# Feeding an integer feed-forward part from inside the rope attention's last two units

## The edit

The columns of the feed-forward part and its gate/up weights now share the storage that the attention's columns `kv_hi` and `kv_lo` hold (`share`), so that they can be written before the attention ends. In the attention's last two units:

- ScalarE rounds the gate and up weights of chunk 0, normalises row tiles 0 to 3 and rounds their columns; GpSimd splits the two weight chunks; TensorE turns the four tiles in two pairs between the last projections; VectorE makes the low parts.
- `turn(u + 1)` and `weigh(u + 1)` come earlier on TensorE, `add_up(u + 1)` and `out_low(u)` earlier on VectorE. `round_out` no longer waits for the projection of row tile 3.
- The statistics of row tiles 6 and 7 move from the attention to the start of the feed-forward part.
- In the feed-forward part the h = 0 half of chunk 0 starts without a turn of its own. Row tiles 4 to 7 are turned between the two halves (before, between gate and up of h = 0); tiles 6 and 7 are normalised on ScalarE. `over` is gone and `rnd` has one half.

```diff
@@ Intake @@
-        self.user = [max([s for s in range(t) if bank_of[s] == bank_of[t]], default=-1) for t in range(NT)]
+        self.user = [max([s for s in range(first, t) if bank_of[s] == bank_of[t]], default=first - 1) for t in range(NT)]
+        hi, lo = dest or (st.kv_hi, st.kv_lo)
-        self.xn_done = [sem(f"xn_done{h}") for h in range(HALF)]
+        self.xn_done = [sem(f"xn_done{i}") for i in range(NT // 2)]
...
@@ attention @@
+        if following:
+            early = Intake(st, f"{tag}_early", 1, [st.spare[:, i] for i in range(4)], sco, (0, 1) * 4, dest=following.columns)
@@ attention, tensor @@
                 project(g, 0, 3, 0)
                 weigh(u)
                 project(g, 0, 3, 1)
+                turn(u + 1)
                 project(g, 1, 0, 0)
                 project(g, 1, 1, 0)
-                turn(u + 1)
+                weigh(u + 1)
                 project(g, 1, 2, 0)
-                weigh(u + 1)
                 project(g, 1, 3, 0)
-                for t in range(4):
-                    project(g, 1, t, 1)
+                project(g, 1, 0, 1)
+                eng.wait_ge(sco_drained, SJ * UNITS)
+                early.turn(eng, 0)
+                early.turn(eng, 1)
+                project(g, 1, 1, 1)
+                early.turn(eng, 2)
+                early.turn(eng, 3)
+                project(g, 1, 2, 1)
+                project(g, 1, 3, 1)
                 return
@@ attention, vector @@
-                    else:
+                    elif row < EARLY_STATS:      # EARLY_STATS = 6
                         eng.bn_stats(st.stats[:, row], st.x[:, row]).then_inc(st.stats_done, 1)
...
                 scale_scores(u + 1)
+                add_up(u + 1)
+                out_low(u)
                 add_out(g, 0, 3)
-                out_low(u)
-                add_up(u + 1)
                 scale_rows(eng, st, chain, 1, 0)
                 out_low(u + 1)
-                for t in range(4):
-                    add_out(g, 1, t)
+                add_out(g, 1, 0)
+                early.lower_x(eng, 0)
+                early.lower_x(eng, 1)
+                add_out(g, 1, 1)
+                early.lower_x(eng, 2)
+                early.lower_x(eng, 3)
+                add_out(g, 1, 2)
+                add_out(g, 1, 3)
@@ attention, scalar @@
-                    if i == 0:
-                        g, h = u // 4, u % 4 // 2
-                        done = (g, 0) if h == 1 else (g - 1, 1)
-                        if done[0] >= 0:
-                            eng.wait_ge(proj_full, proj_job["out", *done, 3] + 1)
...
             round_out(u)
             if not tail:
+                following.round_chunk(eng, 0, 0, 0, 0, P)
+                following.round_chunk(eng, 1, 0, 0, 0, P)
                 copy_turned(u + 1)
                 round_out(u + 1)
+                for t in range(4):
+                    early.normalise_late(eng, t)
+                for t in range(4):
+                    early.round_x(eng, t)
@@ attention, gpsimd @@
                 normalise(UNITS - 1)
+                eng.wait_ge(st.rows_scaled, HALF + 1)
+                following.split_chunk(eng, 0, 0, 0, 0, P)
+                following.split_chunk(eng, 1, 0, 0, 0, P)
@@ FfnWeights @@
+    def share(self, hi, lo):
+        flat_hi, flat_lo = (t[:].rearrange("p k t -> p (k t)") for t in (hi, lo))
+        n = KT * TOK
+        self.columns = [flat_hi[:, i * n:(i + 1) * n].rearrange("p (k t) -> p k t", k=KT) for i in range(2)]
+        n = 4 * KT * P
+        self.gu_hi, self.gu_lo = (flat_lo[:, i * n:(i + 1) * n].rearrange("p (a b k n) -> p a b k n", a=2, b=2, k=KT)
+                                  for i in range(2))
@@ int_ffn @@
-            chain.step(eng.tensor_scalar(rnd[:m, h], mag[:m, h], QBITS, ROUND, ALU.min, ALU.add), it)
-            chain.step(eng.scalar_tensor_tensor(over[:m, h], rnd[:m, h], ROUND, mag[:m, h], ALU.subtract, ALU.is_gt), it)
-            return eng.scalar_tensor_tensor(flo[:m, h], rnd[:m, h], ROUND, over[:m, h], ALU.subtract, ALU.subtract)
+            chain.step(eng.tensor_scalar(rnd[:m], mag[:m, h], QBITS, ROUND, ALU.min, ALU.add), it)
+            chain.step(eng.scalar_tensor_tensor(flo[:m, h], rnd[:m], ROUND, mag[:m, h], ALU.subtract, ALU.is_gt), it)
+            return eng.scalar_tensor_tensor(flo[:m, h], rnd[:m], ROUND, flo[:m, h], ALU.subtract, ALU.subtract)
@@ int_ffn, scalar @@
-            weights.round_chunk(eng, 0, 0, 0, 0, P)
-            weights.round_chunk(eng, 1, 0, 0, 0, P)
-            for t in range(4):
-                intake.round_x(eng, t)
             weights.round_chunk(eng, 2, 0, 0, 0, P)
+            intake.normalise_late(eng, 6)
+            intake.normalise_late(eng, 7)
@@ int_ffn, gpsimd @@
-            weights.split_chunk(eng, 0, 0, 0, 0, P)
-            weights.split_chunk(eng, 1, 0, 0, 0, P)
             eng.wait_ge(st.rows_scaled, 4)
             weights.split_chunk(eng, 2, 0, 0, 0, P)
@@ int_ffn, vector @@
-            for t in range(4):
-                intake.normalise(eng, t)
-            for t in range(4):
-                intake.lower_x(eng, t)
+            for t in range(EARLY_STATS, NT):
+                eng.bn_stats(st.stats[:, t], st.x[:, t]).then_inc(st.stats_done, 1)
             scale_rows(eng, st, rows_chain, 1, 1)
-            for t in range(4, NT):
-                intake.normalise(eng, t)
+            intake.normalise(eng, 4)
+            intake.normalise(eng, 5)
@@ int_ffn, tensor @@
-            for t in range(4):
-                intake.turn(eng, t)
             def body(c, sub, m, m_next):
                 split.need(eng, c, 2)
                 for h in range(HALF):
-                    if isinstance(c, int) and c == 0:
-                        eng.wait_ge(intake.x_split, 4 * h + 4)
+                    if isinstance(c, int) and c == 0 and h == 1:
+                        for t in range(4, NT):
+                            intake.turn(eng, t)
+                        eng.wait_ge(intake.x_split, 4)
                     pair_drained.need(eng, c, h + 1 - PAIRS)
                     for i in range(2):
-                        if isinstance(c, int) and c == 0 and h == 0 and i == 1:
-                            for t in range(4, NT):
-                                intake.turn(eng, t)
                         last = split_product(eng, banks[4 * sub + 2 * h + i][:m], [
...
-                             x_cols(st.kv_hi, k, h), x_cols(st.kv_lo, k, h))
+                             x_cols(x_hi, k, h), x_cols(x_lo, k, h))
```

More of the change, by code:

```diff
@@ L94 @@
 LATE_STATS = 5
+EARLY_STATS = 6
 def need(eng, sem, n):
@@ L187, with __init__ @@
 class Intake:
-    def __init__(self, st, tag, stage, xn, banks, bank_of, together=False, ctx_stage=None, ctx_round=0):
+    def __init__(self, st, tag, stage, xn, banks, bank_of, together=False, ctx_stage=None, ctx_round=0,
+                 dest=None, first=0):
         def sem(name):
@@ L196, in __init__ @@
         self.bank = [banks[i] for i in bank_of]
-        self.user = [max([s for s in range(t) if bank_of[s] == bank_of[t]], default=-1) for t in range(NT)]
-        self.x_source = 0 if st.kv_hi.shape[2] == TOK else 1
-        self.hi, self.lo = columns(st.kv_hi, together), columns(st.kv_lo, together)
-        self.xn_done = [sem(f"xn_done{h}") for h in range(HALF)]
+        self.first = first
+        self.user = [max([s for s in range(first, t) if bank_of[s] == bank_of[t]], default=first - 1) for t in range(NT)]
+        hi, lo = dest or (st.kv_hi, st.kv_lo)
+        self.x_source = 0 if hi.shape[2] == TOK else 1
+        self.hi, self.lo = columns(hi, together), columns(lo, together)
+        self.xn_done = [sem(f"xn_done{i}") for i in range(NT // 2)]
         self.turned, self.x_rounded, self.x_split = sem("x_turned"), sem("x_rounded"), sem("x_split")
-        self.ctx_rounded = sem("ctx_rounded")
-        self.ctx_split = [sem(f"ctx_split{i}") for i in range(NT // 2)]
+        if ctx_stage:
+            self.ctx_rounded = sem("ctx_rounded")
+            self.ctx_split = [sem(f"ctx_split{i}") for i in range(NT // 2)]
     def x_dest(self, tile, t):
@@ L220, in normalise @@
         eng.wait_ge(st.rows_scaled, HALF * self.stage + t // 4 + 1)
-        need(eng, self.turned, t - ring + 1)
+        need(eng, self.turned, t - ring + 1 - self.first)
         eng.tensor_scalar(self.xn[t % ring], st.x[:, t], st.agg[:, t, 0:1], st.rstd[:, t:t + 1],
-                          ALU.subtract, ALU.mult).then_inc(self.xn_done[t // 4], 1)
+                          ALU.subtract, ALU.mult).then_inc(self.xn_done[t // 2], 1)
     def normalise_late(self, eng, t):
@@ L227, in normalise_late @@
         eng.wait_ge(st.rows_scaled, HALF * self.stage + t // 4 + 1)
-        need(eng, self.turned, t - ring + 1)
+        need(eng, self.turned, t - ring + 1 - self.first)
         eng.activation(self.xn[t % ring], st.x[:, t], ACT.Identity, bias=st.shift[:, t:t + 1], scale=st.rstd[:, t:t + 1])\
-           .then_inc(self.xn_done[t // 4], 1)
```

(34 more changed lines are left out.)

## The computation

```python
# stage 1: rope attention, 32 query heads, 8 key heads, head size 128
x = x + attention_rope(layernorm(x), ctx) @ wo
# stage 2: integer feed-forward, inner size 1376, ternary weights
xf    = layernorm(x) / 128
gate, up = xf @ w_gate.T, xf @ w_up.T
inter = trunc(clip(silu(gate) * up * 128, -128, 127))
x = x + trunc(clip((inter @ w_down.T) * 128, -128, 127))
# stage 3: attention with q/k norms;  stage 4: int8 fake-quantised feed-forward with gelu
```

## Baseline

| what | value |
|---|---|
| time, median of 3 | 1547.54 us |
| profiled execution: its time, and its span | 1544.8 us, 1543.0 us |
| TensorE (PE) busy | 1480.2 us, 96% |
| VectorE (DVE), ScalarE (ACT), GpSimd (POOL) busy | 62%, 38%, 37% |
| chain that ended last, PE's share | 47%, of it 35% in the attention projections |
| last projection matmul of the attention ends | 579.04 us |
| last statistics of the attention on DVE end | 580.49 us |
| first DVE instruction of the feed-forward part | 581.02 us |
| PE busy, 580 to 585, 585 to 590, 590 to 595 us | 1.88, 3.22, 3.59 of 5.00 us each |
| PE busy from 595 us on | 5.00 of 5.00 us |

### Its profile

The page is one execution under the profiler, slowest core; times in us unless marked ns, Lnnn a source line. Parts: engine busy times, 40 slices in busy tenths (PEclk is TensorE's granted clock), DMA queues, the critical chain, the costliest instruction groups (busy, mean ns, idle before and its releaser), DMA issues.

```text
span 1543.0 us, 28746 instructions
## 1 busy us (share of the span) xinstructions
PE 1480.2 (96%) x11536; PEld 1270.6 (82%) x11536; DVE 957.3 (62%) x1989; ACT 592.0 (38%) x1428; POOL 565.0 (37%) x468
## 2 busy tenths in 40 slices
PE   6899999999999998999899999999999999999986
PEld 5788888888888876887788899888889988888973
DVE  7656666665656667666866556455655645565588
ACT  4312132222213214442355353444435344444556
POOL 4535364444436314652134122222312222231258
PEclk9999999999999999999899999999999999999998
DMA  6101020111102003220102011110201101020201
GB/s 196 42 29 48 22 69 23 47 29 42 42 28 63 7 21 96 62 76 21 42 28 70 1 42 28 28 42 14 57 1 42 29 28 42 8 61 3 79 6 55
DMA packets 84302, 64.45 MB, mean 42 GB/s; under 512 B 7280, under 2 KB 71024, under 8 KB 84176
## 3 DMA queue, kind: packets, MB, share of 16 engines
q1 hardware_dynamic: 83600, 62.47, 14.1%
q10 hardware_dynamic: 576, 0.20, 0.1%
HBM read 60.56 MB, written 2.10 MB: 41 GB/s over the span
## 4 chain that ended last, share of the span: by engine, by line
PE 47%; DVE 2%; POOL 1%; issue 1%; ACT 0%; DVEq 0%; ACTq 0%; POOLq 0%
PE att_proj L70 35%; PE att_att L791 4%; PE att_sco L749 4%; PE att_att L766 2%; PE att_proj L713 1%; PE att_sco L728 1%; POOL ffn_y L471 0%; DVE ffn_top L423 0%; DVE ffn_y L465 0%; POOL x_rows L409 0%; DVE ffn_y L419 0%; PE att_att L237 0%; DVE stats L378 0%; DVE x_rows L1034 0%; ACT ffn_y L430 0%
## 5 line engine op out<-in xcount | busy, mean ns | idle before, releaser
L147 POOL TENSOR_TENSOR att_w_lo<-w_raw,att_w_hi 128x512 fp32r<-128x512 f32 x160 | 203.5, 1296 | 208.8 <-ACT att_w_hi L142 201.4
L1385 POOL TENSOR_TENSOR att_probs<-att_probs,att_total 128x512 f32<-128x512 f32 x64 | 82.8, 1294 | 461.0 <-DVE att_total L1018 344.6
L70 PE MATMUL att_proj<-att_w_hi,kv_hi 128*128 128x256 f32 x768 | 221.4, 288 | 11.0 <-DVE kv_lo L255 11.0
L70 PE MATMUL att_proj<-att_w_lo,kv_hi 128*128 128x256 f32 x768 | 216.7, 282 | 0.0
L70 PE MATMUL att_proj<-att_w_hi,kv_lo 128*128 128x256 f32 x768 | 216.5, 282 | 0.0
L70 PE MATMUL att_proj<-att_w_hi,att_o_hi 128*128 128x512 f32 x512 | 206.2, 403 | 5.1 <-issue 4.6
L70 PE MATMUL att_proj<-kv_hi,att_w_hi 128*128 128x512 f32 x512 | 208.3, 407 | 1.5 <-DVE kv_lo L246 1.5
L1034 DVE TENSOR_TENSOR x_rows<-att_proj,x_rows 128x512 f32<-128x512 f32 x128 | 88.4, 690 | 183.8 <-PE att_proj L70 183.8
L70 PE MATMUL att_proj<-kv_lo,att_w_hi 128*128 128x512 f32 x512 | 202.4, 395 | 0.0
L70 PE MATMUL att_proj<-kv_hi,att_w_lo 128*128 128x512 f32 x512 | 202.3, 395 | 0.0
L70 PE MATMUL att_proj<-att_w_lo,att_o_hi 128*128 128x512 f32 x512 | 201.0, 393 | 0.0
(11 more groups left out here) (166 smaller groups left out, 2854.6 us busy)
## 6 DMA issues: line engine op xcount, KB each, us to landing
w_raw<-in_wq SPq DMA_DIRECT2D x64, 256.0 KB, 3.0
w_raw<-in_wo SPq DMA_DIRECT2D x64, 256.0 KB, 2.8
w_raw<-in_wk SPq DMA_DIRECT2D x16, 256.0 KB, 3.1
w_raw<-in_wv SPq DMA_DIRECT2D x16, 256.0 KB, 3.4
w_raw<-in_gate_t SPq DMA_DIRECT2D x10, 256.0 KB, 2.9
w_raw<-in_up_t SPq DMA_DIRECT2D x10, 256.0 KB, 3.1
w_raw<-in_down_t SPq DMA_DIRECT2D x10, 256.0 KB, 3.0
spare<-in_ctx_t SPq DMA_DIRECT2D x4, 512.0 KB, 6.3
```

Of the source, the lines that this page charges most:

```text
L70: ins = eng.matmul(out, a, b, start=(first and n == 0), stop=(last and n == 3 * len(terms) - 1))
L147: eng.tensor_tensor(self.lo[:, chunk], self.raw[:, n % RAW_SLOTS], raw(self.hi[:, chunk]), ALU.subtract)\
L1385: eng.tensor_tensor(probs[:, u % 2, 0:n], probs[:, u % 2, 0:n], total[:, u % 2, 0:n].unsqueeze(2).broadcast_to([P, n, KL]), ALU.mult)\
```

## On the chip

The edit hardly moved the run time (-0.42%).

The kernel after takes 1540.86 us (median of 5 runs, 1540.28 to 1543.86) where the kernel before took 1547.27 us beside it (5 runs, 1544.31 to 1549.71). The ratio is 0.9958, with a 95% interval of 0.9944 to 0.9971: 6.4 us less, between 4.5 and 8.7.

A forecast was written before the change was run, and what follows sets the result against it. TensorE was taken to bound the kernel nearly everywhere, but not where the change acts; the second half starting at 592.3 and not 598.0 saves 5.7 us, for a forecast of 1542.0 us, range 1539.5 to 1545.2.

The forecast's parts named there:

- The wait in the tail: In the attention's tail, TensorE's 2.75 us wait for unit 30's rounding goes; about 0.9 us of waiting stays, for unit 31's probabilities.
- The early transposes: Sixteen transposes come into the attention's tail on TensorE and take 2.2 us, from 1.11 us for two tiles.
- The change of blocks: Between attention and feed-forward part: last projection ends near 578.5, next block starts near 579.9 us; before, the gap was 8.3.
- The new wait: Between chunk 0's halves: columns of tiles 4 to 7 wait for chunk 1's down weights, near 589; TensorE idle some 4.5 us.
- The clock: Before the change, part of the stretch up to the second half went at reduced clock, 0.76 on average from 585 to 590.
- its other side: Tail turns stall 3 us, clock falls after the new idle stretch (2 us), down load 3 us later: 1549.8 us; slower 0.04.
- The sum: Second half of chunk 0 starts at 592.3 and not 598.0: 5.7 us saved, which nothing later should take back.

## Afterwards

### Why the prediction was right, and where it was not

The forecast was 1542.0 us (1539.5 to 1545.2), faster; the time measured was 1540.86. The mechanism was the one forecast, with one cause told by half, one slip in a sum, and one cost left out. Below, a half is one of the two halves of chunk 0, first row tiles 0 to 3 and then 4 to 7, and the handover is the stretch from unit 31's score products on TensorE to the activation behind the second half.

**The main cause.** TensorE's gap between the attention's last projection and the first gate matmul went from 8.29 us to 1.64 us, because the columns of row tiles 0 to 3 and the first weights were ready. The 16 transposes for that cost 2.10 us in the attention's tail, and the new order of that tail had won 3.01 us first. Later 1.18 us were given back between the first gate matmul and the second half (10.76 us before, 11.94 after), where TensorE now stands for 4.27 us. The sum, -3.01 + 2.10 - 6.65 + 1.18, is the 6.38 us by which the second half starts earlier. Neither piece does it alone: the new order by itself took 1545.99 us where before took 1548.19 (ratio 0.9984), everything but the new order took 1546.35 us (0.9984), and everything but the early work 1547.13 us (0.9993, interval 0.9984 to 1.0003).

**The wait in the tail.** Forecast: 2.75 us become 0.9. Measured: 0.56, and with the order changed alone the last projection ended 3.01 us earlier. The direction and the place were right; the size had help. The trace of before has a second wait of TensorE in this tail, 0.51 us ahead of the projections of unit 31, which the forecast did not name and which went too. And the forecast's own terms (579.04 - 2.75 + 0.9 + 2.2) give 579.4 us for the last projection and not its 578.5: the 0.9 us is not in the sum. Measured on the scale of before (starts of after less 2.70 us) it was 578.1. That the next step came out near is thus partly luck. The forecast laid the old wait to the rounding, and named the earlier low part beside it. The trace of before shows that VectorE held the low part too, since it added and measured a row tile from 562.60 to 564.01 us before it turned to the low part:

```profile
562.60 0.69 DVE L1034 TENSOR_TENSOR x_rows<-att_proj,x_rows 128x512 f32<-128x512 f32 x1 [2.27 <-PE att_proj L70]
...
563.93 1.27 DVE L1028 TENSOR_TENSOR att_o_lo<-att_att,att_o_hi 128x512 fp32r<-128x512 f32 x2
```

The change moves both, and they were not run apart.

**The early transposes.** Forecast: 2.2 us for 16, from two tiles' 1.11 us. Measured: 2.10 us (the last projection at 21.37 us after unit 31's scores in after, 19.27 with the order alone).

**The change of blocks.** Forecast: the first gate matmul at 579.9, 23.1 us after unit 31's scores. Measured: 23.01, which is 579.8 on the scale of before.

**The new wait.** Forecast: TensorE idle 4.5 us between the halves, because ScalarE rounds the columns of row tiles 4 to 7 only after chunk 1's down weights, whose load is queued behind the context. Measured: 4.27. The order was right, and so was the load as a limit, but it was half of the cause. The down weights landed at 590.70 us and ScalarE took them up at 590.72. ScalarE could not have come sooner, since it had been busy since 586.48 us without an idle bracket, with two normalisings, a table load of 1.28 us and two roundings of weights. In a kernel where all loads had landed, each of these roundings took 0.52 us. At that pace the columns would have started at about 591.10 us and not at 591.26, so by this estimate earlier loads alone would have won 0.16 us; a ScalarE that was free earlier would have met the same load at 590.70. On the scale of before the down weights came at 588.0 us and not near 589, and the second half started at 591.7 and not at 592.3. With the columns rounded ahead of the three weight chunks, and so behind neither, the stand fell to 2.58 us, chunk 1 did not wait, and the kernel took 1539.41 us.

**The clock.** The forecast told of the reduced clock (0.76) in before beside the time to be won, and gave it no price. It had none there: up starts 7.94 us after gate in before, and 7.95 us in the kernel with the new order alone, though all 12 gate matmuls ran at half clock there. TensorE waited for VectorE's normalising in any case. The error was the other one: the forecast said that nothing later would take the gain back, keeping a fall of the clock for its other side. In after the stand of 4.27 us is followed by half clock where nothing hides it: 1.74 us lost in the second half. With the stand filled by 16 useless matmuls the clock stayed at 1.00 in that half and 1.57 us of that came back there. The kernel did not get faster by it (1540.64 us): TensorE is not full to the end, as the forecast had it, and the profile of the filled kernel lost 1.7 us at half clock behind a stand of 1.83 us further on. The Trainium skill, "TensorE: Matmul & The Clock Gate", section "What's actually happening", says that the array has only a full and a half rate and that idleness leads back to the half rate; this case's traces agree, with matmuls of 128x512 starting every 0.23 us or every 0.43 us, and the slower ones behind stands.

**The sum.** Forecast for the start of the second half: 5.7 us earlier (1547.54 less that is 1541.8, which the forecast rounds to 1542.0). Measured in the traces: 6.38, less the 1.74 of the clock, 4.64 at the activation behind it. The timed difference is 6.4 us (4.5 to 8.7). That it is nearer the upper figure has a cause that the runs point to and do not settle. A second profile of before had 48.55 us in the handover where the first had 46.97, because the old 2.75 us wait was followed by half clock that time; against it the kernel after is 6.22 us shorter. Taking the wait out removes this risk too. How often that happens was not measured. So the forecast time came out well in part by luck: it left out a loss of 1.74 us in after and one of up to 1.57 us in before, and these two work against each other.

### What to carry to other kernels

At a change of stage, count from the last useful matmul of one stage to the first of the next, and look for the piece of preparation that needs only results that are long there; it can be made between the last products if the order of the tail leaves TensorE room for it. What is moved leaves a new wait behind: ask which engine's queue that wait runs through, not only which load it mentions, as a queue can be reordered in two lines. Compare such changes over the stretch that they touch, since half-clock stretches elsewhere move single executions by more than the change, and then look at what comes behind it: filling a stand with useless matmuls won 1.57 us in the stretch and nothing in the time.

### What the runs showed of the hardware

Stands of TensorE of the same length are sometimes followed by half clock and sometimes not. In before, the wait of 2.75 us was followed by 1.00 in one profile and by 0.68 and then 0.50 in the other. Further on, between the last gate and up products and the first down product, TensorE stands for 1.83 us in all eight profiles. In the kernel with the stand between the halves filled by useless matmuls the clock fell behind it (708 to 712 us, the timeline row and the first window below), and in the other seven it did not (second window: the kernel after, 712 to 716 us, the same work). The windows have the columns as above.

```profile
708.54 0.47 PE L1768 MATMUL ffn_bank<-ffn_down_hi,ffn_hid 128*128 128x512 f32 x1 [1.83 <-DVE ffn_hid L1715]
```

```profile
708.00:712.00 4.00, 3.46 (x11) 2.74 (x12) 2.19 (x5) 1.15 (x2) 0.77 (x1) 0.71 0.00 0
```

```profile
712.00:716.00 4.00, 3.45 (x15) 2.93 (x16) 2.20 (x5) 1.15 (x2) 0.77 (x1) 1.00 0.00 0
```

The Trainium skill, "TensorE: Matmul & The Clock Gate", section "What's actually happening", says that the number of slow matmuls of one kernel differs from run to run, which the two profiles of before bear out.

VectorE's normalising of a row tile took 0.50 us by itself and 1.45 us beside GpSimd's splitting of weights. In before the first two at the start of the feed-forward part took 1.00 us together and the next two 2.90:

```profile
581.02 1.00 DVE L222 TENSOR_SCALAR ffn_act<-x_rows,agg,rstd 128x512 f32<-128x512 f32 x2 [0.53 <-PEq L558]
...
581.79 2.76 POOL L1519 TENSOR_TENSOR ffn_gu_lo<-w_raw,ffn_gu_hi 128x512 fp32r<-128x512 f32 x2 [14.63 <-ACT ffn_gu_hi L1512]
581.93 2.90 DVE L222 TENSOR_SCALAR ffn_val<-x_rows,agg,rstd 128x512 f32<-128x512 f32 x2
```

The Trainium skill, "SBUF — State Buffer", section "Who interferes with whom", names this VectorE operation, when its operands let it use two ports, among those that contend with GpSimd for one shared pair, and says that the later one waits for the whole of the earlier. The rows agree in so far as VectorE's 1.45 us is close to the 1.38 us of one GpSimd split. It was not tested by itself. With the order changed alone, GpSimd's split began 0.48 us after VectorE's first normalising and not 0.77 us, and the way to the first gate matmul was 0.62 us longer; that the one made the other was not tried either.
